# PSUM banks dealt anew in the attention heads of a two-layer transformer kernel: maxima in two pairs of banks, scores in three single ones

### Which function is being tuned?

```python
scores = jnp.einsum('bhqd,bhkd->bhqk', qh, kh) * scale
scores = jnp.clip(jnp.nan_to_num(scores, nan=-1000000000.0), -CLAMP, CLAMP)
idx = jnp.arange(S, dtype=jnp.float32)
decay = jnp.exp(-LAMBDA_DECAY * TIME_STEP * jnp.abs(idx[:, None] - idx[None, :]))
scores = scores * decay[None, None, :, :]
attn = jax.nn.softmax(scores, axis=-1)
out = jnp.einsum('bhqk,bhkd->bhqd', attn, vh)
...
x = x + _L0_attn_ref(xn, ...) + _L0_ffn_ref(xn, ...)
xn = _layernorm(x, axis=-1)
x = x + _L1_attn_ref(xn, ...) + _L1_ffn_ref(xn, ...)
```

### What was edited?

Maxima get banks 3 to 6 as two pairs. TensorE fills a pair with two chunks, and one reduction over 1024 columns (axes XY) reads it. Scores, diagonal blocks and turned maxima share a ring of three single banks, 0 to 2; each chunk of scores is released by its own exponential of 512 columns, four a step in place of two of 1024. The order of TensorE's work within a step changes, and ScalarE takes the diagonal block after the first chunk of a step and not ahead of it. GpSimd waits for the one chunk that holds its block. The turned maxima have semaphores of their own. In the projection stage the second half's queries and keys use banks 0, 1, 2 and 7 and one wait is added.

```diff
-RING = 3
+SINGLES = 3
+PAIRS = 2
...
+    for h in range(H):
+        for kb in range(NT):
             todo = maxima_at(h, kb)
...
+            pair += [(*todo, half) for half in range(2)] if todo else []
+            single += [("scores", h, kb, 0)]
+            single += [("diagonal", h, kb // 4, 0)] * (kb % 4 == 0)
+            single += [("turn", h + 1, 0, 0)] * (kb == NT - AHEAD and h + 1 < H)
+            single += [("scores", h, kb, c) for c in range(1, NC)]
...
 def bank_of(*use):
-    return 4 + PLACE[use] % RING
+    return PLACE[use] % SINGLES
+
+def banks_of(*use):
+    first = SINGLES + 2 * (PLACE_OF_PAIR[use] % PAIRS)
+    return slice(first, first + 2)
...
         def qk_bank(i):
-            return ps[:, 4 + i % 4 if i < HALF else i % 4, :]
+            return ps[:, 4 + i % 4 if i < HALF else (0, 1, 2, 7)[i % 4], :]
...
+                if i == HALF + 3:
+                    pe.wait_ge(f_ready, b * NP + 2 * HALF)
...
         def bank_free(pe, b, use):
...
+            if what == "diagonal":
+                pe.wait_ge(pd_ready, (b * H + h) * (NT // 4) + (kb + 1 + 1))
+            elif what == "turn":
+                pe.wait_ge(turned, b * H + (h + 1))
             else:
-                pe.wait_ge(mx_read, b * TAKES + TAKEN[before])
+                pe.wait_ge(prob_ready, (b * H + h) * (NC * NT) + (NC * kb + c + 1))
...
+        def maxima_tensor(pe, b, h, qb, half):
...
+            if place >= PAIRS:
+                pe.wait_ge(mx_read, b * REDUCED + (place - PAIRS + 1))
+            banks = ps[:, banks_of(h, qb, half), :]
+            for c in (2 * half, 2 * half + 1):
+                bank = banks[:, c % 2, :]
...
             last.then_inc(mx_ready, 1)
...
-                nc.vector.tensor_reduce(mx4[:, h % 2, qb, c:c + 1], ps[:, bank_of(*use), :], AX, ALU.max).then_inc(mx_read, 1)
+                nc.vector.tensor_reduce(mx4[:, h % 2, qb, half:half + 1], ps[:, banks_of(h, qb, half), :],
+                                        mybir.AxisListType.XY, ALU.max).then_inc(mx_read, 1)
...
             def step(h, kb):
...
+                scores(h, kb, 0)
                 if kb % 4 == 0:
                     diagonal(h, kb)
-                scores(h, kb, 0)
                 if todo and todo[1] == 0:
                     pe.wait_ge(opnd_loaded[todo[0] % SETS], (set_uses(b, todo[0]) + 1) * LOADS_A_HEAD)
                 maxima(0)
-                scores(h, kb, 1)
                 if kb == NT - AHEAD and h + 1 < H:
                     turn_tensor(pe, b, h + 1)
+                scores(h, kb, 1)
                 maxima(1)
-                maxima(2)
+                scores(h, kb, 2)
+                scores(h, kb, 3)
                 if kb:
                     values(h, kb - 1)
                 elif h:
                     values(h - 1, NT - 1)
-                maxima(3)
...
-                    for half in range(2):
-                        a.wait_ge(sc_ready, n * (2 * NT) + (2 * kb + half + 1))
-                        if half == 0:
+                    for c in range(NC):
+                        a.wait_ge(sc_ready, n * (NC * NT) + (NC * kb + c + 1))
+                        if c == 0:
                             a.wait_ge(pv_done, n * NT + (kb + 1))
-                        nc.scalar.activation(prob[kb % 2][:, half * 2 * CH:(half + 1) * 2 * CH],
-                                             ps[:, 2 * half:2 * half + 2, :].rearrange("p a n -> p (a n)"),
+                        nc.scalar.activation(prob[kb % 2][:, c * CH:(c + 1) * CH], ps[:, bank_of("scores", h, kb, c), :],
                                              ACT.Exp, scale=1.0 / S_UP).then_inc(prob_ready, 1)
+                        if c == 0 and kb % 4 == 0:
+                            diagonal(h, kb // 4)
...
-                    g.wait_ge(prob_ready, n * (2 * NT) + (2 * kb + (kb * P) // (2 * CH) + 3))
+                    g.wait_ge(prob_ready, n * (NC * NT) + (NC * kb + (kb * P) // CH + 1))
```

More of the change, by code:

```diff
@@ L39, in maxima_at, with bank_uses @@
     return (head, qb) if head < H else None
[L42 to L47, removed]
+def bank_uses():
+    single = [("turn", 0, 0, 0)]
+    pair = [(0, qb, half) for qb in range(NT) for half in range(2)]
+    pair += [(1, qb, half) for qb in range(AHEAD) for half in range(2)]
     for h in range(H):
         for kb in range(NT):
-            uses += [("diagonal", h, kb // 4, 0)] * (kb % 4 == 0)
             todo = maxima_at(h, kb)
[L52 to L61, removed]
+            pair += [(*todo, half) for half in range(2)] if todo else []
[3 more added lines that the diff above has]
+            single += [("scores", h, kb, c) for c in range(1, NC)]
+    return single, pair
+SINGLE, PAIR = bank_uses()
+PLACE = {use: i for i, use in enumerate(SINGLE)}
+PLACE_OF_PAIR = {use: i for i, use in enumerate(PAIR)}
+REDUCED = len(PAIR)
 def bank_of(*use):
-    return 4 + PLACE[use] % RING
+    return PLACE[use] % SINGLES
+def banks_of(*use):
+    first = SINGLES + 2 * (PLACE_OF_PAIR[use] % PAIRS)
+    return slice(first, first + 2)
 CLAMP = 10000.0
@@ L486, in program @@
         assert used[0] <= VALS + NT * D + 2 * S + 2 * CH + SETS * NT * 32
-        HEADS_END = VALS + NT * D + 2 * S + 2 * CH + SETS * NT * 32 + 2 * NT * NC + SETS * P // 2
+        HEADS_END = VALS + NT * D + 2 * S + 2 * CH + SETS * NT * 32 + 2 * NT * 2 + SETS * P // 2
         part = carve(PB * 2 * 2 * CH // 2, at=HEADS_END).bitcast(fp16).rearrange("p (a s c n) -> p a s c n", a=PB, s=2, c=2)
@@ L547, in proj_tensor @@
             for qb in range(AHEAD):
-                for c in range(NC):
-                    maxima_tensor(pe, b, 1, qb, c)
+                for half in range(2):
+                    maxima_tensor(pe, b, 1, qb, half)
                 if qb == 0:
@@ L555, in first_maxima_tensor @@
             for qb in (2 * pair, 2 * pair + 1):
-                for c in range(NC):
-                    maxima_tensor(pe, b, 0, qb, c)
+                for half in range(2):
+                    maxima_tensor(pe, b, 0, qb, half)
         def proj_scalar(a, b):
@@ L652, in program @@
         vst = [carve(NT * 32).rearrange("p (t n) -> p t n", t=NT) for _ in range(SETS)]
-        mx4 = carve(2 * NT * NC).rearrange("p (a t c) -> p a t c", a=2, t=NT)
+        mx4 = carve(2 * NT * 2).rearrange("p (a t c) -> p a t c", a=2, t=NT)
         mrow = [carve(P // 2).bitcast(fp16) for _ in range(SETS)]
@@ L658, in program @@
         mx_ready, mx_read, mxh_ready = sem("mx_ready"), sem("mx_read"), sem("mxh_ready")
+        turn_ready, turned = sem("turn_ready"), sem("turned")
         sc_ready, dg_ready = sem("sc_ready"), sem("dg_ready")
@@ L680, in bank_free @@
         def bank_free(pe, b, use):
-            if PLACE[use] < RING:
+            if PLACE[use] < SINGLES:
                 return
[L684 to L687, removed]
-            else:
-                pe.wait_ge(mx_read, b * TAKES + TAKEN[before])
-        def maxima_tensor(pe, b, h, qb, c):
-            use = ("maxima", h, qb, c)
+            what, h, kb, c = SINGLE[PLACE[use] - SINGLES]
@@ L694, in maxima_tensor @@
+            if what == "diagonal":
+                pe.wait_ge(pd_ready, (b * H + h) * (NT // 4) + (kb + 1 + 1))
+            elif what == "turn":
+                pe.wait_ge(turned, b * H + (h + 1))
+            else:
+                pe.wait_ge(prob_ready, (b * H + h) * (NC * NT) + (NC * kb + c + 1))
+        def maxima_tensor(pe, b, h, qb, half):
             s = sets[h % SETS]
-            bank_free(pe, b, use)
-            edge = min(max(P * (qb + 1) - c * CH, 0), CH)
-            bank = ps[:, bank_of(*use), :]
@@ L698, in maxima_tensor @@
[L698 to L703, removed]
+            place = PLACE_OF_PAIR[h, qb, half]
@@ new lines, in maxima_tensor @@
+            if place >= PAIRS:
[3 more added lines that the diff above has]
+                bank = banks[:, c % 2, :]
+                edge = min(max(P * (qb + 1) - c * CH, 0), CH)
+                if edge:
+                    last = nc.tensor.matmul(bank[:, 0:edge], rows_of(s[QF], c, slice(P * qb, P * (qb + 1))),
+                                            rows_of(s[KR], c, slice(c * CH, c * CH + edge)), start=True, stop=True)
+                if edge < CH:
+                    last = nc.tensor.matmul(bank[:, edge:CH], rows_of(s[QR], c, slice(P * qb, P * (qb + 1))),
+                                            rows_of(s[KF], c, slice(c * CH + edge, (c + 1) * CH)), start=True, stop=True)
@@ L710, in turn_tensor, with maxima_vector @@
             pe.wait_ge(mxh_ready, b * H + (h + 1))
[L711 to L716, removed]
-                nc.vector.tensor_reduce(mx4[:, h % 2, qb, c:c + 1], ps[:, bank_of(*use), :], AX, ALU.max).then_inc(mx_read, 1)
-            if qb == NT - 1 and c == NC - 1:
-                v.wait_ge(mx_read, b * TAKES + TAKEN[use])
+            nc.tensor.transpose(ps[0:NT, bank_of(*use), 0:P], mxall[:, h, :], ident[:]).then_inc(turn_ready, 1)
+        def maxima_vector(v, b, h, qb, halves=range(2)):
```

(46 more changed lines are left out.)

### What did one profiled run look like?

How to read it: one execution, slowest core, us unless ns; L and a number is a source line. 1 busy time by engine, 2 the same in 40 slices (tenths; PEclk the granted TensorE clock), 3 DMA queues, 4 the chain that set the end, 5 groups by cost and what they waited for, 6 DMA issues and landing times.

```text
span 5068.7 us, 92352 instructions
## 1 busy us (share of the span) xinstructions
PE 4281.1 (84%) x25473; PEld 1835.6 (36%) x25473; DVE 3789.8 (75%) x6667; ACT 2698.4 (53%) x3690; POOL 1810.1 (36%) x2881
## 2 busy tenths in 40 slices
PE   2799999788879999877977999978796899996979
PEld 1222222356522222244641222225563222222656
DVE  6699998573469999666338999958544899994843
ACT  2278888322238888822233888872223588885222
POOL 0144444431014444543002444444201344444510
PEclk7699999899869999988986999999897799998989
DMA  4411111100131111010022111100003111111000
GB/s 121 149 37 56 56 57 35 37 0 11 61 129 55 55 55 55 22 37 0 17 99 90 57 58 57 56 32 13 1 25 124 70 55 55 55 55 40 0 1 17
DMA packets 134397, 254.29 MB, mean 50 GB/s; under 512 B 21152, under 2 KB 92720, under 8 KB 131376
## 3 DMA queue, kind: packets, MB, share of 16 engines
q1 hardware_dynamic: 133936, 248.72, 14.2%
HBM read 179.46 MB, written 72.35 MB: 50 GB/s over the span
## 4 chain that ended last, share of the span: by engine, by line
DVE 36%; PE 34%; issue 18%; DMA 3%; POOL 3%; SPq 3%; DVEq 2%; ACT 2%; POOLq 0%; PEldq 0%; ACTq 0%
DVE arena L717 23%; PE ps L763 7%; PE ps L1516 4%; PE ps L702 3%; PE ps L699 3%; PE ps L1496 2%; DVE arena L226 2%; DMA arena<-inv_dram 2%; PE ps L1357 1%; DMA qk_rows<-arena 1%; PE ps L1375 1%; DVE arena L217 1%; DVE arena L227 1%; PE ps L1366 1%; PE ps L1520 1%
## 5 line engine op out<-in xcount | busy, mean ns | idle before, releaser
L717 DVE TENSOR_REDUCE arena<-ps 128x1 f32<-128x512 f32 x4096 | 2549.3, 683 | 54.9 <-PE ps L702 24.5
L838 ACT ACTIVATE arena<-ps 128x1024 f32<-128x1024 f32 x2048 | 1981.9, 1024 | 414.7 <-PE ps L746 229.2
L763 PE MATMUL ps<-arena 128*32 128x512 f32 x8192 | 1095.5, 607 | 45.3 <-POOL arena L870 25.0
L699 PE MATMUL ps<-arena 48*128 48x512 f16 (+3 forms) x2560 | 882.1, 364 | 94.5 <-DMA arena<-qk_rows 28.8
L702 PE MATMUL ps<-arena 48*128 48x512 f16 (+3 forms) x2304 | 809.1, 366 | 117.6 <-DVE arena L717 81.6
L868 POOL TENSOR_TENSOR arena<-arena,mask 128x128 f32<-128x128 f32 x1024 | 466.4, 456 | 1139.2 <-ACT arena L838 1127.8
L702 PEld LDWEIGHTS ps<-arena 48*128 48x128 f16 x2304 | 217.3, 95 | 935.2 <-DVE arena L717 896.6
L746 PE MATMUL ps<-arena 49*128 49x512 f16 (+3 forms) x2304 | 537.9, 345 | 7.6 <-ACT arena L838 6.5
L750 PE MATMUL ps<-arena 49*128 49x512 f16 (+3 forms) x2560 | 528.8, 349 | 8.3 <-ACT arena L838 7.6
L870 POOL TENSOR_TENSOR arena<-arena 128x128 f32<-128x128 f32 x1024 | 464.6, 454 | 80.3
L699 PEld LDWEIGHTS ps<-arena 48*128 48x128 f16 x2560 | 226.6, 94 | 704.5 <-DVE arena L717 655.9
(11 more groups left out here) (176 smaller groups left out, 4826.6 us busy)
## 6 DMA issues: line engine op xcount, KB each, us to landing
arena<-qk_rows SPq DMA_DIRECT2D x512, 256.0 KB
qk_rows<-arena SPq DMA_DIRECT2D x192, 256.0 KB, 3.6
X<-in_L_attn_x SPq DMA_DIRECT2D x16, 512.0 KB, 4.0
arena<-in_decay SPq DMA_DIRECT2D x4, 2048.0 KB, 8.8
num_dram<-osb SPq DMA_DIRECT2D x256, 32.0 KB
arena<-num_dram SPq DMA_DIRECT2D x4, 2048.0 KB
arena<-inv_dram SPq DMA_DIRECT2D x8, 1024.0 KB
out_x<-arena SPq DMA_DIRECT2D x64, 128.0 KB, 1.7
```

Of the source, the lines that this page charges most:

```text
L699: last = nc.tensor.matmul(bank[:, 0:edge], rows_of(s[QF], c, slice(P * qb, P * (qb + 1))), rows_of(s[KR], c, slice(c * CH, c * CH + edge)) ...
L717: nc.vector.tensor_reduce(mx4[:, h % 2, qb, c:c + 1], ps[:, bank_of(*use), :], AX, ALU.max).then_inc(mx_read, 1)
L763: last = nc.tensor.matmul(ps[32 * c:32 * c + 32, 7, :], vst[h % SETS][:, kb, :], prob[kb % 2][:, c * CH:(c + 1) * CH], start=(kb == 0), st ...
L838: nc.scalar.activation(prob[kb % 2][:, half * 2 * CH:(half + 1) * 2 * CH], ps[:, 2 * half:2 * half + 2, :].rearrange("p a n -> p (a n)"), ...
```

### What were the times without the change?

| | |
|---|---|
| time, median of 3 runs | 5067.61 us (5066.61 to 5069.01) |
| profiled execution: time, span | 5070.49 us, 5068.7 us |
| PE, DVE, ACT, POOL busy, share of the span | 84%, 75%, 53%, 36% |
| the same from 500 to 600 us (heads stage of the first batch entry) | 92.8%, 98.2%, 80.3%, 47.4% |
| granted clock of TensorE from 500 to 600 us | 1.00 |
| reductions of maxima (L717) in the whole span | 4096, 2549.3 us busy |
| the same from 299.5 to 839.8 us | 834, each 669 to 693 ns |
| exponentials of scores (L838) in the whole span | 2048, 1981.9 us busy |
| the same from 840.1 to 880.0 us (no maxima left in this batch entry) | 33, each 1018 to 1045 ns |
| values matmuls (L763) in the whole span | 8192, 1095.5 us busy |

### Did it help?

Slower: a run takes 1.7% more time than it did.

The change makes the kernel slower: 5157.44 us, median of 4 runs (5143.05 to 5163.45), against 5067.11 us (5065.87 to 5069.01). The ratio is 1.0174, 95% interval 1.0161 to 1.0186: clear of the noise, though by a bar of 2% it would still count as the same time. The profiled execution took 5163.45 us, span 5161.6 us.

What follows compares the result with a forecast made beforehand. VectorE's reductions were taken to bound the heads; a step falls from 2.59 to about 2.49 us, 1024 x 0.10 = 100 us off, less 5 us lost where no maxima run, so 95 us: 4973 us, range 4885 to 5100 us.

Steps and rivals of the forecast that it cites:

- the floor that I took from the kernel before: Heads stage: the loop exponential, GpSimd, values, exponential already needs 2.42 us a step where there are no maxima.
- That VectorE bounds the heads stage, and gets less work: Heads stage: VectorE busy 98.2%, its reductions 45.4% of the chain of waits; two of four reductions a step saved.
- The size of the saving: VectorE's reductions of maxima: 0.09 us fixed part each, 2048 saved, 185 us at most, a step of about 2.41 us.
- That ScalarE has room for four short exponentials: ScalarE in the heads: a step goes from 1.84 to 2.00 us, plus 0.12 us for diagonals, still under 2.41 us.
- allowed 5 us for the change there: Steps where no maxima run: 5 us lost in all, set against 100 us off elsewhere.
- the fill of a pair against VectorE's reading of the other: TensorE in the heads: after 1.00 us of values, scores and a whole pair must be filled within about 1.16 us.
- the way to the other side: Three score banks for four: TensorE waits on ScalarE and VectorE in turn; 0.05 us longer steps give 5120 us; slower 0.20.
- The diagonal block, which I counted only as 0.12 us of ScalarE's work: ScalarE in the heads: diagonals add 0.12 us a step to the 2.00 us of the short exponentials.

### Why was the prediction wrong?

I predicted 4973 us, in 4885 to 5100 us, and gave a slower kernel a chance of 0.20 and the same time 0.06. It took 5157.44 us against 5067.11 us, a ratio of 1.0174 (1.0161 to 1.0186). The step that failed is the floor that I took from the kernel before and left in place for the changed one, where a longer loop through three score banks sets the step.

**The main cause.** The maxima were given a fourth bank and the scores lost theirs. With three banks for the scores, chunk 3 of a step can't be computed before the exponential of chunk 0 of the same step is done. The values matmuls, 0.99 us long, stand behind chunk 3 in TensorE's list, and chunk 0 of the next step behind them. The chain of waits shows the loop in full: exponential 0.64 us, signal 0.05, chunk 3 0.39, values 0.99, next chunk 0 and its signal 0.43, together about 2.5 us, in steps in which VectorE has no work at all. A kernel with four single score banks, short exponentials and everything else as before took 5068.27 us, the same as before (ratio 1.0002, 0.9992 to 1.0011). With three of those banks and no other edit it took 5393.07 us. That is the price of the bank in the old order of work, 325 us. In the changed kernel, with its new order, the maxima chunks don't stand in the loop and an ordinary step takes 2.47 us, not 2.72 us; it loses 90 us. The new order wasn't run with four score banks, so its own share is not shown.

**That VectorE bounds the heads stage, and gets less work: right for the kernel before, wrong for the one after.** From 500 to 600 us VectorE was 98.2% busy there and is 90.5% busy after the change. When each pair of banks was read by two short reductions again, the changed kernel took 5165.11 us, 7.7 us more. The saving was off the path.

**The size of the saving was off, too.** I took 0.09 us as the fixed part of a reduction, from 0.624 us of busy time per reduction in the heads, where not every reduction follows the one before it without a gap. Back to back, with nothing to wait for, 40 reductions of 512 columns took 24.00 us in the kernel before and 20 of 1024 columns 22.71 us in the changed one:

```profile
222.04 24.00 DVE L717 TENSOR_REDUCE arena<-ps 128x1 f32<-128x512 f32 x40
```

```profile
221.75 22.71 DVE L730 TENSOR_REDUCE arena<-ps 128x1 f32<-128x1024 f32 x20
```

So two short ones take 1.200 us, a long one 1.136 us, and a reduction saved is worth 0.064 us, 131 us over 2048 of them and not 185 us. The Trainium skill (Perfetto Trace Analysis, Optimizing Scalar/DVE Operations) puts the overhead of a VectorE operation on PSUM at about 125 ns and says that larger operations can improve throughput where the engine is saturated. By that, as an estimate from that page, 256 us of VectorE's work would have come off; the trace shows about half of its figure for these reductions, and the measurement decides.

**That ScalarE has room for four short exponentials: right.** They took 2.06 us a step against 1.94 us for two long ones, and the kernel with them alone, on four score banks, was no slower (5068.27 us).

**That the old loop of exponential, GpSimd and values sets a floor of 2.42 us: the step that failed.** I read 2.42 us a step off the stretch from 840 to 880 us of the kernel before, which I took to be without maxima, and allowed 5 us for the change there. The reading was wrong to begin with. Reductions of maxima still ran for most of that stretch, to 870.4 us:

```profile
L717 DVE TENSOR_REDUCE arena<-ps x49: 680/681/693, 839.8 to 870.4; 128x1 f32<-128x512 f32 x49
```

Steps without maxima took 2.23 us in the kernel before. And that figure didn't stay either: three groups of four such steps went from 26.70 to 31.18 us, 2.23 to 2.60 us a step, 4.5 us in each batch entry where I had allowed 5 us in all. Beside the maxima the new loop is a step of 2.47 us, or 2.96 us with a diagonal block, where I expected 2.49 us on average; a head's average was 2.66 us. I had priced the fill of a pair against VectorE's reading of the other, but never walked the ring of three score banks, once with four uses a step and once with five. I named the three score banks only as the way to the other side, at 5120 us: the right direction, with 0.05 us a step assumed and no loop worked out. A head's steps became 0.06 us longer on average, and those at the end of the stage 0.37 us.

**The diagonal block, which I counted only as 0.12 us of ScalarE's work, is where the loss in the heads shows.** This block is computed once in four steps, in a bank of its own. In the kernel before that bank came from the ring of maxima banks, and the step took 2.57 us. In the changed one it is a score bank, chunk 3 waits for its exponential, and the step takes 2.96 us: 1.55 us more in the four such steps of a head, while the other twelve are 0.52 us quicker together. With the block's matmuls left out and its bank out of the ring, but with the work of ScalarE and GpSimd kept, the changed kernel took 5108.68 us, 49 us less, and the diagonal step fell to 2.47 us; the same edit brought only 22 us in the kernel before. The four diagonal steps of a head gave back 1.9 us, but about 1.0 us of it was lost again in the steps behind them, where GpSimd's mask of 1.29 us held up the values matmuls.

**What stays open.** Whether some order of TensorE's work makes three score banks as good as four isn't known. One other was tried, values ahead of chunk 3: it made ordinary steps 2.39 us, but closed a loop through GpSimd of 3.14 us in four steps of a head and took 5288.4 us. And the sum has a part that isn't the loop: in the profiled run the heads of the second batch entry grew by 33 us and not by 22 us, because the granted clock fell to 0.50 (the lower level, 1.2 GHz) while its last steps were still running:

```profile
2160.00:2180.00 20.00, 16.39 (x93) 3.56 (x92) 0.00 (x0) 15.07 (x31) 7.31 (x14) 0.79 0.03 6
2180.00:2200.00 20.00, 18.30 (x73) 3.24 (x76) 0.00 (x0) 11.46 (x23) 6.55 (x12) 0.50 0.00 1
```

The third figure from the right is the granted clock. Between 2160 and 2171.5 us, before the values matmuls went from 1.06 to 1.93 us, TensorE was never idle for longer than 0.64 us. The 20 us between the quickest and the slowest of the four runs (5143.05 and 5163.45 us) go with mean granted clocks of 0.924 and 0.918; what makes the clock fall there in one run and not in another isn't shown.

### What carries over to other kernels?

A buffer moved from one stream to another is priced on the stream that loses it: write down, for each use of the shorter ring, which reader it now waits for, and what stands behind it in the in-order list. If the wait is for a reader of the same step and a long block stands behind it, the step becomes the sum of the loop, whatever the busiest engine saves. A consumer that is 98% busy is only the first limit; read the second from steps in which it has no work, make sure by its rows that it has none there, and ask whether the change moves that one. The Trainium skill (Perfetto Trace Analysis, Optimization Strategy) says that the same gap repeated on an engine that should be saturated can mean too few buffers in PSUM; the trace agrees: VectorE's idle time before its reductions went from 54.9 to 244.4 us, and the buffers that were short were those of another stream.

### What did the runs show of the hardware?

The maximum over two adjacent PSUM banks in one reduction costs nothing extra over two reductions of one bank each: 1.136 us for 1024 columns back to back, against 0.600 us for 512. An exponential of 512 columns follows another after 0.49 us (2.06 us for four), against 1.94 us for two of 1024, so halving them costs ScalarE 0.12 us a step. And the granted clock of TensorE can fall from 1.00 to 0.50 (1.2 GHz) within the last steps of the heads: in the run with the diagonal block's bank out of the changed kernel, those steps went from 2.47 to 3.77 us, in two batch entries of four. In the kernel before TensorE waited about as much there (busy for 16.33 of 20 us from 2120 to 2140 us, against 16.39 of 20 us from 2160 to 2180 us in the changed kernel, where the clock fell), and its clock stayed at 1.00; what made the difference isn't shown.
